# Dealing the positions of an 8x8 block half over partitions four apart, and copying borders two channel parts at a time

**Profiler page.** The page is one execution under the profiler, slowest core; times in us unless marked ns, Lnnn a source line. Parts: engine busy times, 40 slices in busy tenths (PEclk is TensorE's granted clock), DMA queues, the critical chain, the costliest instruction groups (busy, mean ns, idle before and its releaser), DMA issues. The chain is left out here.

```text
span 932.2 us, 34606 instructions; the slowest of 8 cores (924.4 to 932.2 us)
## 1 busy us (share of the span) xinstructions
PE 786.1 (84%) x13931; PEld 612.9 (66%) x13931; DVE 669.4 (72%) x2420; ACT 610.6 (66%) x1265; POOL 568.3 (61%) x506
## 2 busy tenths in 40 slices
PE   6778898999877978999977978999977787899984
PEld 4556766777656856677755856677755675577762
DVE  4571567999971557999992366999988163578886
ACT  3563177999774068899865057899868106689874
POOL 3230147898882046899884035898987003589997
PEclk9868989999988989999998989999999998889996
DMA  6784411122214421122213521122222530001111
GB/s 166 218 264 93 97 54 53 53 62 70 62 43 99 85 78 52 54 70 62 70 53 73 110 79 53 45 62 70 62 78 69 117 67 27 20 28 53 53 53 51
DMA packets 42847, 70.57 MB, mean 76 GB/s; under 512 B 7360, under 2 KB 38472, under 8 KB 42688
## 3 DMA queue, kind: packets, MB, share of 16 engines
q1 hardware_dynamic: 40449, 61.26, 23.2%
q10 hardware_dynamic: 2240, 7.11, 3.6%
HBM read 41.55 MB, written 12.58 MB: 58 GB/s over the span
## 5 line engine op out<-in xcount | busy, mean ns | idle before, releaser
L713 ACT ACTIVATE kept<-ps 64x256 f32<-64x256 f32 (+3 forms) x384 | 188.2, 490 | 170.8 <-PE ps L668 122.3
L713 ACT ACTIVATE area<-ps 128x384 f32<-128x384 f32 (+4 forms) x450 | 221.6, 552 | 101.3 <-PE ps L703 41.9
L1073 POOL TENSOR_TENSOR small<-small,power 128x4 f32<-128x4 f32 (+4 forms) x98 | 135.4, 1382 | 80.7 <-DVE small L883 78.5
L1105 POOL TENSOR_TENSOR area<-area 128x768 f32<-128x768 f32 x64 | 94.1, 1470 | 85.8 <-DVE area L1010 85.5
L1058 DVE TENSOR_SCALAR area<-area,cols 128x512 f16<-128x512 f16 x192 | 129.0, 722 | 2.8 <-ACT area L713 2.4
L1003 DVE TENSOR_TENSOR area<-ps,table 128x384 f32<-128x384 f32 x144 | 66.4, 507 | 62.7 <-PE ps L532 59.4
L447 PE MATMUL ps<-wv_s,win 97*64 97x96 f32 x1428 | 89.4, 277 | 22.6 <-ACT win L713 19.9
L1130 POOL CAST area<-area 128x1536 fp8e5<-128x1536 f16 x64 | 96.7, 1510 | 18.9 <-DVE area L1058 18.9
L970 DVE COPY v_own<-ps 128x408 f32<-128x408 f32 (+1 forms) x64 | 38.2, 608 | 89.5 <-PE ps L568 88.9
L447 PEld LDWEIGHTS ps<-wv_s,win 97*64 97x64 f32 x1428 | 74.5, 156 | 38.9 <-issue 28.0
L624 PEld LDWEIGHTS ps<-kept,area 128*64 128x64 f32 x1536 | 69.5, 145 | 43.2 <-issue 39.4
(11 more groups left out here) (84 smaller groups left out, 1589.5 us busy)
## 6 DMA issues: line engine op xcount, KB each, us to landing
kept<-in_xr SPq DMA_DIRECT2D x93, 192.0 KB, 2.5
area<-in_xw SPq DMA_DIRECT2D x64, 192.0 KB, 2.5
out<-area SPq DMA_DIRECT2D x64, 192.0 KB, 1.9
conv_own<-in_own SPq DMA_DIRECT2D x16, 384.0 KB, 6.7
area<-v_own ACTq DMA_DIRECT2D x40, 102.0 KB
area<-v_own SPq DMA_DIRECT2D x40, 102.0 KB
conv_halo<-in_halo SPq DMA_DIRECT2D x16, 192.0 KB, 7.0
area<-v_own ACTq DMA_DIRECT2D x60, 25.5 KB
```

The source lines that it names most:

```text
L713: return nc.scalar.activation(o, i, ACT.Copy, scale=scale)
L1073: gp.tensor_tensor(small[:, k, 2, lo:hi], small[:, k, 1, lo:hi], power[:, lo:hi], ALU.pow).then_inc(s_rl, 1)
L1105: gp.tensor_tensor(pp, pp, rowmax.unsqueeze(2).broadcast_to([128, 12, 64]), ALU.subtract).then_inc(s_sub, 1)
```

**Old kernel.**

- time before, median of 3 runs: 937.43 us (936.42 to 937.81)
- the profiled execution's own time: 934.03 us
- its span on the slowest core: 932.2 us
- TensorE matmul busy: 786.1 us (84%)
- VectorE / ScalarE / GpSimd busy: 669.4 / 610.6 / 568.3 us
- border copies, per issuing engine: 124 issues, 535 to 2227 ns each
- DMA queue q10: packets, MB, share of 16 engines: 2240, 7.11, 3.6%
- DMA queue q1: packets, MB, share of 16 engines: 40449, 61.26, 23.2%
- TensorE conv stage of the four bands: from 80.5, 290.7, 505.0 and about 729 us

**Computes.**

```python
V = conv1x1(x, Wv, bv); QK = conv1x1(x, Wqk, bqk)     # x is normalised over channels before
q, k, v = windows(roll(concat(QK, V), -4))            # 8x8 windows, 64 positions
attn = softmax(q @ k.T * SCALE + bias + MASK)
out = roll(attn @ v, 4)
conv = depthwise5x5(reflect_pad(V, 2), Wdw) + bdw     # V over the border of every block
x = x + conv1x1(conv + out, Wp, bp)
t = tokens(x)
t = t + ffn(layernorm(t), W1, b1, W2, b2)             # 96 -> 384 -> 96
```

**Patch.** Position p of a half moves from partition p to partition 4(p mod 16) + p/16 (the matrices, masks, bias table and input order follow). Border copies take every fourth partition, are cut where a run of 16 positions ends, and carry two parts of 24 channels each. So a plain band has 2 x 9 copies per pair of parts in place of 2 x 7 per part, and waits are per pair.

```diff
+def place(p):
+
+    return 4 * (p % 16) + p // 16
...
-        def view(t, offset, parts, *dims, at=0):
+        def view(t, offset, parts, *dims, at=0, every=1):
...
-            return bass.AP(whole.tensor, whole.offset + at * step + offset, [[step, parts]] + [list(d) for d in dims])
+            return bass.AP(whole.tensor, whole.offset + at * step + offset, [[every * step, parts]] + [list(d) for d in dims])
...
-        s_halo = [sem(f"s_halo{k}") for k in range(C // CHUNK)]
+        s_halo = [sem(f"s_halo{k}") for k in range(2)]
...
-            yield own, own + LAST_ROWS, 16, -1, 0
-            yield own + 16, own + FIRST_ROWS, 16, 1, 0
-            yield own + 32, other + OUTER, 16, 0, side
-            yield own + 48, other + LAST_ROWS, 4, -1, side
-            yield own + 52, other + OUTER, 4, 1, side
-            yield own + 56, other + LAST_ROWS + 12, 4, -1, 0
-            yield own + 60, other + FIRST_ROWS + 8, 4, 1, 0
+            runs = ((own, LAST_ROWS, 16, -1, 0), (own, FIRST_ROWS, 16, 1, 0), (other, OUTER, 16, 0, side),
+                    (other, LAST_ROWS, 4, -1, side), (other, OUTER, 4, 1, side),
+                    (other, LAST_ROWS + 12, 4, -1, 0), (other, FIRST_ROWS + 8, 4, 1, 0))
+            to = 0
+            for half, of, n, down, side in runs:
+                while n:
+                    parts = min(n, 16 - of % 16)
+                    yield own + place(to), half + place(of), parts, down, side
+                    to, of, n = to + parts, of + parts, n - parts
...
-            for stored in ((), (9, 10), (11, 12, 13, 14), (15,))[chunk]:
+            for stored in ((9, 10), (11, 12, 13, 14, 15))[pair]:
                 eng.wait_ge(s_st[stored % STORES], 16 * UN // STORES)
...
-                    eng.dma_start(view(area, REGION * chunk + PART * row, parts, (1, n), at=to),
-                                  view(v_own, v_at(chunk, source) + side, parts, (1, n), at=of)
-                                  ).then_inc(s_halo[chunk], 16)
+                    eng.dma_start(view(area, REGION * 2 * pair + PART * row, parts, (REGION, 2), (1, n), at=to, every=4),
+                                  view(v_own, v_at(2 * pair, source) + side, parts, (PLANE, 2), (1, n), at=of, every=4)
+                                  ).then_inc(s_halo[pair], 16)
...
-                    if first == 0:
-                        pe.wait_ge(s_halo[chunk], 16 * border_copies(wrap))
+                    if first == 0 and chunk % 2 == 0:
+                        pe.wait_ge(s_halo[chunk // 2], 16 * border_copies(wrap))
...
+                link(v.tensor_copy(table[:, 0, :, :].rearrange("p h (i q) -> p h q i", q=4),
+                                   runs_s.rearrange("p h (q i) -> p h q i", q=4)))
```

More of the change, by code:

```diff
@@ L169, in build @@
         masks_s = early(192).rearrange("p (k m) -> p k m", k=3)
+        runs_s = early(HEADS * 64).rearrange("p (h m) -> p h m", h=HEADS)
         b2_f = early(C)
@@ L320, in halo_copies, with copy_borders @@
             own, other, side = 64 * w, 64 * (1 - w), 1 if w else -1
-            yield own, own + LAST_ROWS, 16, -1, 0
-            yield own + 16, own + FIRST_ROWS, 16, 1, 0
-            yield own + 32, other + OUTER, 16, 0, side
-            yield own + 48, other + LAST_ROWS, 4, -1, side
-            yield own + 52, other + OUTER, 4, 1, side
-            yield own + 56, other + LAST_ROWS + 12, 4, -1, 0
-            yield own + 60, other + FIRST_ROWS + 8, 4, 1, 0
+            runs = ((own, LAST_ROWS, 16, -1, 0), (own, FIRST_ROWS, 16, 1, 0), (other, OUTER, 16, 0, side),
[7 more added lines that the diff above has]
+                    to, of, n = to + parts, of + parts, n - parts
         def border_copies(wrap):
-            return 20 if wrap else 14
-        def copy_borders(eng, w, chunk, wrap):
-            if chunk == 0:
+            copies = [down for w in range(2) for _, _, _, down, _ in halo_copies(w)]
+            return len(copies) + (copies.count(1) if wrap else 0)
+        def copy_borders(eng, w, pair, wrap):
+            if pair == 0:
                 eng.wait_ge(s_ve, units_of(wrap))
-            for stored in ((), (9, 10), (11, 12, 13, 14), (15,))[chunk]:
+            for stored in ((9, 10), (11, 12, 13, 14, 15))[pair]:
                 eng.wait_ge(s_st[stored % STORES], 16 * UN // STORES)
@@ L396, in body @@
             def body(band, wrap, nxt):
-                for chunk in range(1, C // CHUNK):
-                    copy_borders(sp, 0, chunk, wrap)
+                copy_borders(sp, 0, 1, wrap)
                 sp.wait_ge(s_arrived, 4)
@@ L781, in body @@
                 store_k(qk_bank(0) + 1).then_inc(s_qk0_e, 1)
-                for chunk in range(1, C // CHUNK):
-                    copy_borders(act, 1, chunk, wrap)
+                copy_borders(act, 1, 1, wrap)
                 meet(act, "act")
@@ L941, in constants @@
                     n = (r1 - r0) * (c1 - c0)
-                    keys = table[:, 0, :, at_key:at_key + n]
+                    keys = runs_s[:, :, at_key:at_key + n]
                     at_key += n
@@ L1086, in body @@
                 blocks = win[0:C, 0:NB * rows, :].rearrange("p (r b) k -> p r b k", b=NB)
-                for a, b in ((0, 12), (20, 40)):
-                    last = gp.tensor_copy(blocks[:, :, NB - 1, 64 + a:64 + b], blocks[:, :, 0, 64 + a:64 + b])
+                for a, n in ((0, 12), (20, 12), (32, 8)):
+                    run = slice(64 + place(a), 64 + place(a) + 4 * n - 3, 4)
+                    last = gp.tensor_copy(blocks[:, :, NB - 1, run], blocks[:, :, 0, run])
                 last.then_inc(s_wrapped, 1)
@@ L1092, in body @@
                     windows = blocks[:, :, 1:NB, :].rearrange("p r b (w k) -> p r (b w) k", w=2)
-                    for a, b in ((4, 8), (28, 48), (56, 64)):
-                        gp.tensor_copy(windows[:, WROWS - 1, :, a:b], windows[:, WROWS, :, a:b])
+                    for a, n in ((4, 4), (28, 4), (32, 16), (56, 8)):
+                        run = slice(place(a), place(a) + 4 * n - 3, 4)
+                        gp.tensor_copy(windows[:, WROWS - 1, :, run], windows[:, WROWS, :, run])
                 meet(pool, "pool")
@@ L1136, in _, with _runs @@
             over_bands(pool, body)
-def _pixels(np):
+def _runs():
     order = []
@@ L1144, in _pixels @@
         order += run if row_first else sorted(run, key=lambda a: (a[1], a[0]))
+    return order
+def _pixels(np):
+    order = [a for _, a in sorted((place(p), a) for p, a in enumerate(_runs()))]
     row, col = np.array(order * 2).reshape(2, 64, 2).transpose(2, 0, 1)
@@ L1194, in _conv_index @@
     outer = np.arange(OUTER, OUTER + 16)
-    r, c = row[0], mirrored[0]
+    r, c = np.array(_runs()).T
     rows = [r[last] - WS, r[first] + WS, r[outer], r[last[:4]] - WS, r[outer[:4]] + WS, r[last[12:]] - WS, r[first[8:12]] + WS]
@@ L1198, in _conv_index @@
     rows, columns = np.concatenate(rows), np.concatenate(columns)
+    placed = np.argsort([place(p) for p in range(64)])
+    rows, columns = rows[placed], columns[placed]
     halves = [tap(rows, WS - 1 - columns if w else columns, row[w], col[w]) for w in range(2)]
```

**Outcome.** The kernel now needs 1.7% more time.

The changed kernel took 953.03 us (median of 4 runs, 947.82 to 953.83) against 936.92 us before (932.90 to 937.81): a ratio of 1.0169, with a 95% interval of 1.0121 to 1.0216. It is slower by some 16 us, and above the range that was forecast (928 to 952). In some executions, of any kernel, one die shows a lower clock and takes some per cent longer (959.58 us once for the kernel before, 979.95 and 974.71 us for the one with single parts four apart); ratios leave these out.

What follows compares the result with a forecast made beforehand. TensorE's convolution stage sets the time, with at most about 18 us in reach. 937.4 + 8.8 (first border and readout) - 4.2 (later waits) + 0.3 (setup copy) = 942.3 us, lowered to 940.5; range 928 to 952.

Steps and rivals of the forecast that it cites:

- The first border comes 2.5 us later: TensorE's first border wait, asking for parts 0 and 1 in 9 issues for 7: 2.5 us later in first and last band.
- ScalarE's readout comes 1.9 us later in the second and third band: ScalarE's bank readout stands behind 9 issues (8.6 us) in place of 7 (6.65 us): 1.9 us later in each band.
- The waits for later parts, 4.2 us, go: TensorE's convolution waits for later parts: 4.2 us should go, with 18 issues for 28 and a spread over more partitions.
- the spread ends a mutual hold-up of the transfers: Border-copy issues shorten to about 0.54 us, both waits shrink 1.5 to 2 us per band, about 927 us; faster 0.33.

**Why the prediction was wrong.**

The forecast was 940.5 us (928 to 952) and slower as the likelier side. The measured time was 953.03 us against 936.92. Slower was the likelier side and came true, but the size of 3 us was a fifth of the measured 16 us.

**The main cause.** TensorE's first border product of a band has to wait until all copies of its wait group have landed, and the change put two parts into that group in place of one. With the positions four apart and the cut pieces kept, but one part per copy and wait, the kernel took 941.15 us against 940.09 before on the same chip (ratio 1.003, 0.9995 to 1.0065): the loss is gone. With pairs alone and the positions left where they were it took 973.57 us against 935.15. So the pairs are the cause, and the spread over partitions softens them.

**"The first border comes 2.5 us later."** This is the step that failed. The prediction saw that the wait asks for twice the bytes, but priced it by the number of issues, 9 for 7. The wait grew by 5.1 us in the first band (2.96 to 8.09) and by 6.3 us in the last (4.66 to 10.95). The issues were not what did it: with the same nine issues per engine but one part in each, the waits were 2.84 and 4.31 us, as before. What did it shows in the landings, counted from the stage's first product (medians over the eight cores): copied singly in these pieces, part 0 was there at 7.2 us and part 1 at 13.7 us in the first band, the pair at 12.5 us; in the last band it was 9.7 and 18.9 us, and 16.4 us for the pair. The pair's bytes came no later than part 1 had come, but TensorE's first product, which needs part 0, now waits for both. The trace of before had the size of it: there part 0 had landed at 7.4 us and part 1 at 12.8 us in the first band, 5.5 us apart, and at 10.1 and 18.9 us in the last. With pairs from adjacent partitions the first border product came later still, 15.3 and 22.4 us after the stage's first product, as there the issues grew longer too.

**"ScalarE's readout comes 1.9 us later in the second and third band."** The number came out, for another reason: nine issues took 8.16 us (8.6 forecast) and the waits grew by 2.1 us each (2.82 to 4.89, 3.12 to 5.19). But it isn't the two more issues. Nine issues of single parts four apart took 6.0 us in the second band, as long as the seven before (6.0 us, medians over the cores), and TensorE waited 2.84 and 2.79 us for ScalarE, no longer than before. The spread had made an issue shorter and the second part in it made it longer again, 0.91 us where 0.95 us was taken. That two errors cancel here is luck.

**"The waits for later parts, 4.2 us, go."** About right: 3.4 us fell to 0.3 us. The reason given was fewer issues and more partitions; what the trace shows is that the later pair had time. In the first band it had landed 21.2 us after the stage's first product, and TensorE, which had stood at the first pair until 12.5 us and then had eight groups of about 1.7 us to do on it, didn't need it yet. That isn't a gain of its own: when only parts 2 and 3 were paired, in the same pieces and spread, the wait came back at that pair, 2.0 to 5.0 us per band, and the kernel took 950.53 us against 940.09.

**The strongest other side, "the spread ends a mutual hold-up of the transfers".** That mechanism is real, but it was no match for the doubled wait. ScalarE's queue fell from 3.6% to 2.2% of 16 engines' time for the same 7.1 MB, 537 to 335 us of engine time:

```profile
q10 hardware_dynamic: 1680, 7.10, 2.2%
```

Beside pairs it was worth 25 us (973.57 to 948.39 us with seven uncut copies of the same size, of which some then carry other positions than needed). Beside single parts the spread and the cutting together were worth nothing (ratio 1.003): in the first band the last issue of part 0 ended 1.0 us later (5.3 for 4.3 us after the stage's first product), the landing followed it sooner (1.9 for 3.1 us), and the first border came at 7.3 us for 7.4. What the spread gives single parts in uncut copies is open. The Trainium skill, "SBUF — State Buffer", section "Door 1: The DMA port swizzle", says that four adjacent partitions share a port, so that 16 adjacent ones reach 4 ports; by its table every fourth partition reaches 8. By that rule the trace agrees in direction: 11.7 GB/s per busy engine of ScalarE's queue with adjacent partitions and 18.7 with every fourth, over the whole run. The ports themselves show in no row here.

**The cut pieces.** The prediction named copies of 12, 8 and 4 partitions and gave them no price. They have one: with the same pairs uncut the first border came 1.7 us earlier in the first band and 2.1 us in the last, and the ratio to before was 1.0137 in place of 1.0169 (the intervals overlap). In the three stretches of 4 us from the first issue on the DMA engines were busy for 0.68, 0.57 and 0.88 uncut and 0.55, 0.49 and 0.55 cut. The Trainium skill, "DMA: Bandwidth & Descriptors", section "Why a DMA increments its semaphore by 16 and not by 1", says that a copy runs on the largest number of engines up to 16 that divides its slowest dimension, the lowest-numbered ones. By that rule the cut pieces pile up on a few engines, and the lower share is in line with it; which engines were busy no row here shows, so the reason of the 2 us is not shown.

**Not counted at all: TensorE's clock.** During the long first wait TensorE did nothing, and its granted clock fell from 1.00 to 0.50, the lower level, from about 90 us to 100 us: the groups took 1.6 us in place of 0.93 us, four of them about 2.6 us together. Before the change six of eight cores had such a spell there too, of 3.4 us, and after it all eight one of 6.8 to 10.2 us; so the net cost is less, as the stage grew by 6.2 us and its wait by 5.1. Behind the last convolution stage the granted clock fell from 0.897 to 0.861 and the time grew by 5.4 us. There the clock is the whole difference: cores at the same clock took the same time before and after (164.8 and 164.7 us at 0.88), and over all 56 cores profiled here the stretch is 142 us longer per unit of clock, 5.1 us for 0.036. Whether the pairs bring that lower clock is open: with pairs from adjacent partitions it was 0.897 and the stretch 162.0 us, as before. So of the 19.9 us by which the profiled spans differ, 12.9 lie in the convolution stages and 5.4 in this clock.

**What to carry to other kernels.**

Merging copies to save issues also merges the waits behind them. A merged group can't be there much before its last member used to be (12.5 us for 12.8 us here in the first band, and 15.3 us where the merged copies were slower), so read that landing from the trace of before, and ask what the consumer can still do until then; the number of issues doesn't tell. Spreading SBUF-to-SBUF copies over partitions helps where the transfers are what is waited for, and a cut into smaller pieces takes part of it back.

**What the runs showed of the hardware.**

- With two-part copies from SBUF to SBUF out of adjacent partitions ScalarE's queue moved its 7.10 MB in 3.9% of 16 engines' span of 973.5 us, 11.7 GB/s per busy DMA engine; out of every fourth partition, in seven copies of the same sizes, in 2.5% of 948.0 us, 18.7 GB/s:

```profile
q10 hardware_dynamic: 1680, 7.10, 3.9%
```

```profile
q10 hardware_dynamic: 1680, 7.10, 2.5%
```

- The time of an issue isn't fixed: with a 2-part copy the median was 1.41 us with adjacent partitions and 0.75 us with the same copies four apart (ScalarE's issues of the uncut kernel, below). The copies differ in their partitions alone, so slow transfers hold back the engine that issues, and ScalarE's own work stands behind it (waits of TensorE of 8.9 us and 4.2 us in the second band).

```profile
L355 ACTq DMA_DIRECT2D area<-v_own x62: 591/752/1912, 77.4 to 754.1; - x62
```
